# Shorter score products, the fold's last unit placed sooner, and the first feed-forward products at the end of attention

### What does this kernel compute?

```
h = layernorm(x) * (1 + ca) + sa
q = rmsnorm(rope(h @ Wq_c @ Wq_up))        # 16 heads of 128
k = rmsnorm(rope(h @ Wk));  v = h @ Wv     # one key/value head, window of 128 tokens
ck = rmsnorm(h.reshape(b, t/16, 16*512) @ W_comp)   # 64 compressed blocks a batch
c_out = softmax([q.ck/sqrt(D), sink], block end < position) @ ck
w_out = softmax([50*tanh(q.k/sqrt(D)/50), sink], within the window) @ v
x = x + ga * (((c_out + w_out) @ Wg by 4 groups) @ Wo)
h = layernorm(x) * (1 + cb) + sb
x = x + gb * down(silu(gate(h)) * up(h))   # hidden 1408, integer weights with scales
```

### Which lines change?

The diff has three parts. (A) The keys are laid out with the 192 local ones first, and a score matmul covers 192 + `g.blocks` columns. (B) Unit 3 of the fold is issued before the query product of group 3, ahead of its waits. (C) TensorE does 14 of the 16 matmuls of the first up and gate product at the end of the attention block; the first weights are converted after tail step 2; hfull gets a second buffer; the last tile's store is no longer waited for in the attention block, and the second chunk's rows are loaded before it.

```diff
-KEYS = NB + 3 * R
+LOCAL = 3 * R
+KEYS = LOCAL + NB
...
-    S_COMP, S_OLD, S_NEW, S_WINDOW = S[:, :, 0:NB], S[:, :, NB:NB + R], S[:, :, NB + P:NB + P + R], S[:, :, NB:NB + P]
+    S_COMP, S_OLD, S_NEW, S_WINDOW = S[:, :, LOCAL:KEYS], S[:, :, 0:R], S[:, :, P:P + R], S[:, :, 0:P]
...
+            if opening(g, 3):
+                units.unit(pe, 3)
             wait(pe, f"q_in{g.tile_slot}", g.loaded())
             wait(pe, "q_sc", g.n(1))
...
-            for c, f in ((0, 1), (1, 2), (3, 3)):
+            for c, f in ((0, 1), (1, 2)):
                 if opening(g, c):
                     units.unit(pe, f)
...
-                last = three(S[:, u, 0:KEYS], [(query_parts, (keys[:, 0], keys[:, 1]))])
+                seen = slice(0, LOCAL + g.blocks)
+                last = three(S[:, u, seen], [(query_parts, (keys[:, 0, seen], keys[:, 1, seen]))])
...
+        def first_products():
+            pe.wait_ge(hi_early, 1)
+            pe.wait_ge(norm["h_hi"], 2 * 2)
+            for w in (1, 0):
+                for k in range(KC):
+                    pe.wait_ge(norm["h_lo"], k + 1)
+                    if w == 0:
+                        pe.wait_ge(norm["h_hi"], 2 * KC)
+                    cols = slice(w * C + k * P, w * C + (k + 1) * P)
+                    for x in range(2 if k < KC - 1 else 1):
+                        pe.matmul(bank[w][:], w_hi[:, PLACE[0], cols], norm["hT"][0][:, x, k], start=(k == 0 and x == 0), stop=False)
...
-              after={2: first_transposes})
+              after={2: first_transposes, 4: first_products})
...
+            wait(act, "w_squared", PIECES * CUTS)
             for k in range(KC):
                 act.wait_ge(norm["tr_mm"], k + 1)
-                if k:
-                    act.wait_ge(norm["h_lo"], k)
-                for out in (norm["hT"][0][:, 0, k], norm["hfull"][:]):
+                if k >= 2:
+                    act.wait_ge(norm["h_lo"], k - 1)
+                for out in (norm["hT"][0][:, 0, k], full[k % 2]):
...
-              alone=EVERY, after={0: first_flag, 1: first_statistics, 2: first_normal, 3: first_low, 4: last_low, 5: first_weights})
+              alone=EVERY, after={0: first_flag, 1: first_statistics, 2: first_normal_and_weights, 3: first_low, 4: last_low})
...
-        for t in range(TILES - 3, TILES):
-            store(t, t % 2, t // 2)
...
+        store(TILES - 3, (TILES - 3) % 2)
+        stored((TILES - 3) % 2, (TILES - 3) // 2)
...
+        store(TILES - 2, (TILES - 2) % 2)
         sp.wait_ge(s["w_squared"], PIECES * CUTS)
         sp.wait_ge(s["q_sq"], GROUPS)
         load_ffn_chunk(sp, x_mid, xs_ffn, xs_in, 1)
+        store(TILES - 1, (TILES - 1) % 2)
...
+        for slot in range(2):
+            sp.wait_ge(mid_out[slot], 2 * 16 * (TILES // 2))
...
+                                if n == 0 and q < 2 and (k, q) != (KC - 1, 1):
+                                    continue
```

More of the change, by code:

```diff
@@ L142, in build_program @@
         hi_early = whole.enter_context(nc.semaphore("hi_early"))
+        mid_out = [whole.enter_context(nc.semaphore(f"mid_out{slot}")) for slot in range(2)]
         with ExitStack() as attn:
@@ L968, in attention_programs @@
     words = arena[:, 2 * EARLY * C - PIECE:]
+    full = arena[:, 2 * EARLY * C - W:], norm["hfull"][:]
     names = ("words_in w_squared flagged flag_mm consts q_mm q_sq q_ms q_rs q_sc q_r1 q_rope qT_mm qT_hi qT_lo "
@@ L973, in attention_programs @@
              "cv_mm ao_hi ao_lo wp_mm y_st x_done").split()
-    names += [f"{n}{slot}" for n in ("q_in", "rope_in", "k_in", "v_in", "x_in", "x_out") for slot in range(2)]
+    names += [f"{n}{slot}" for n in ("q_in", "rope_in", "k_in", "v_in", "x_in") for slot in range(2)]
     s = {n: sem("a_" + n) for n in names}
@@ L1403, in channel_low @@
             dve.wait_ge(norm["h_hi"], 2 * k + 2)
-            dve.tensor_tensor(norm["hT"][0][:, 1, k], norm["hfull"][:], norm["hT"][0][:, 0, k].bitcast(F32), ALU.subtract
+            dve.tensor_tensor(norm["hT"][0][:, 1, k], full[k % 2], norm["hT"][0][:, 0, k].bitcast(F32), ALU.subtract
                               ).then_inc(norm["h_lo"], 1)
@@ L1530, in load, with store, stored @@
             load_values(t, slot)
-        def store(t, slot, nth):
+        def store(t, slot):
             sp.wait_ge(s["x_done"], t + 1)
             for half in range(2):
-                sp.dma_start(token_rows(x_mid, t, half), x_t[half_rows(half), slot]).then_inc(s[f"x_out{slot}"], 16)
-            sp.wait_ge(s[f"x_out{slot}"], 2 * 16 * nth + 2 * 16)
+                sp.dma_start(token_rows(x_mid, t, half), x_t[half_rows(half), slot]).then_inc(mid_out[slot], 16)
+        def stored(slot, nth):
+            sp.wait_ge(mid_out[slot], 2 * 16 * nth + 2 * 16)
         def load_x(t, slot):
@@ L1553, in sync @@
         load(2, 0)
-        store(0, 0, 0)
+        store(0, 0)
+        stored(0, 0)
         load_x(2, 0)
@@ L1560, in sync @@
                 t = 2 * n + slot
-                store(2 * n + (slot - 3), 1 - slot, n + (slot - 3) // 2)
+                store(2 * n + (slot - 3), 1 - slot)
+                stored(1 - slot, n + (slot - 3) // 2)
                 load_x(2 * n + (slot - 1), 1 - slot)
@@ L1564, in sync @@
         load_ffn_chunk(sp, x_mid, xs_ffn, xs_in, 0)
-        for t in range(TILES - 3, TILES):
-            store(t, t % 2, t // 2)
-            if t == TILES - 3:
-                load_x(TILES - 1, (TILES - 1) % 2)
-                sp.wait_ge(words_out, 16 * PIECES)
-                sp.wait_ge(s["q_mm"], GROUPS)
-                for h in range(AHEAD_WEIGHTS):
-                    load_weights(sp, h, w_lo, wq_words, w_in)
+        store(TILES - 3, (TILES - 3) % 2)
+        stored((TILES - 3) % 2, (TILES - 3) // 2)
+        load_x(TILES - 1, (TILES - 1) % 2)
+        sp.wait_ge(words_out, 16 * PIECES)
+        sp.wait_ge(s["q_mm"], GROUPS)
+        for h in range(AHEAD_WEIGHTS):
+            load_weights(sp, h, w_lo, wq_words, w_in)
+        store(TILES - 2, (TILES - 2) % 2)
         sp.wait_ge(s["w_squared"], PIECES * CUTS)
@@ L1708, in chunks @@
                             for q, (a, x) in enumerate(passes):
+                                if n == 0 and q < 2 and (k, q) != (KC - 1, 1):
+                                    continue
                                 cols = slice(w * C + k * P, w * C + (k + 1) * P)
                                 last = pe.matmul(GU[2 * (n % 2) + w][:], parts[a][:, PLACE[h], cols], hT[c % 2][:, x, k],
-                                                 start=(k == 0 and q == 0), stop=(k == KC - 1 and q == len(passes) - 1))
+                                                 start=(n > 0 and k == 0 and q == 0), stop=(k == KC - 1 and q == len(passes) - 1))
                     last.then_inc(gu_mm, 1)
```

15 lines of the change are left out of this document (9 added, 6 removed).

### What does the profiler show before the change?

How to read it: one execution, slowest core, us unless ns; L and a number is a source line. 1 busy time by engine, 2 the same in 40 slices (tenths; PEclk the granted TensorE clock), 3 DMA queues, 4 the chain that set the end, 5 groups by cost and what they waited for, 6 DMA issues and landing times. The chain is left out here.

```text
span 956.1 us, 16637 instructions
## 1 busy us (share of the span) xinstructions
PE 884.0 (92%) x5022; PEld 761.0 (80%) x5022; DVE 660.9 (69%) x1256; ACT 573.5 (60%) x1565; POOL 561.8 (59%) x759
## 2 busy tenths in 40 slices
PE   4988899789999999998999999999589999999996
PEld 4977676578988888887888888888477788888885
DVE  4574569589989899999989899898646434332313
ACT  0545454568888888887888788886345423324221
POOL 0165100679999999998899999997123322222222
PEclk9799899889999999999999999999789999999999
DMA  8666669013224133241251422512080020020101
GB/s 272 216 208 242 219 226 301 28 31 112 77 75 144 54 113 97 75 135 46 61 166 53 141 58 66 169 63 77 25 327 1 1 88 1 1 88 1 45 1 45
DMA packets 64372, 99.18 MB, mean 104 GB/s; under 512 B 15920, under 2 KB 44080, under 8 KB 61360
## 3 DMA queue, kind: packets, MB, share of 16 engines
q1 hardware_dynamic: 52176, 70.55, 22.8%
q10 hardware_dynamic: 12128, 27.71, 8.1%
HBM read 80.55 MB, written 26.35 MB: 112 GB/s over the span
## 5 line engine op out<-in xcount | busy, mean ns | idle before, releaser
L1056 PE MATMUL banks<-fold,aoT 128*128 128x512 f32 x768 | 205.5, 403 | 2.2 <-DVE aoT L1276 2.2
L1854 POOL TENSOR_TENSOR gus<-arena,gus 128x512 fp32r<-128x512 f32 x43 | 64.8, 1508 | 183.9 <-ACT gus L1756 183.9
L1056 PEld LDWEIGHTS banks<-fold,aoT 128*128 128x128 f32 x768 | 136.7, 191 | 25.5 <-DVE aoT L1276 2.5
L1820 DVE SCALAR_TENSOR_TENSOR arena<-banks,sg,arena 128x512 f32<-128x512 f32 x44 | 33.0, 751 | 133.8 <-ACT arena L1751 133.8
L1056 PE MATMUL banks<-k_st,qT 128*128 128x256 f32 x768 | 108.0, 290 | 0.0
L1429 POOL TENSOR_TENSOR both<-pp,kons 64x512 fp32r<-64x512 f32 x64 | 103.8, 1621 | 3.8 <-ACT pp L1192 3.8
L1751 ACT ACTIVATE arena<-banks,sg 128x512 f32<-128x512 f32 x44 | 30.2, 687 | 125.5 <-PE banks L1710 125.4
L1710 PE MATMUL banks<-hT_even,w_hi 128*128 128x512 f32 x352 | 87.4, 400 | 12.5 <-issue 9.7
L1056 PEld LDWEIGHTS banks<-k_st,qT 128*128 128x128 f32 x768 | 96.2, 191 | 0.5 <-DVE qT L1321 0.5
L1674 PE MATMUL banks<-w_hi,gus 128*128 128x512 f32 x352 | 87.3, 390 | 1.9 <-DVE gus L1825 1.1
L1710 PEld LDWEIGHTS banks<-hT_even,w_hi 128*128 128x128 f32 x352 | 66.6, 192 | 28.1 <-issue 10.1
(11 more groups left out here) (196 smaller groups left out, 2049.6 us busy)
## 6 DMA issues: line engine op xcount, KB each, us to landing
arena<-in_wq_blocks ACTq DMA_DIRECT2D x8, 1056.0 KB, 4.9
wq_words<-in_wq_blocks ACTq DMA_DIRECT2D x8, 1056.0 KB, 7.2
w_lo<-wq_words SPq DMA_DIRECT2D x11, 768.0 KB, 9.4
go_raw<-in_w_go SPq DMA_DIRECT2D x16, 512.0 KB, 6.2
k_st<-k_parts SPq DMA_DIRECT2D x32, 192.0 KB, 2.8
arena<-in_L_attn_h SPq DMA_DIRECT2D x32, 128.0 KB, 4.5
comp_raw<-in_w_comp SPq DMA_DIRECT2D x16, 256.0 KB, 4.8
v_st<-v_parts SPq DMA_DIRECT2D x32, 128.0 KB, 2.1
```

The source lines that it names most:

```text
L1056: last = pe.matmul(out, lhs[a], rhs[b], start=start and q == 0 and u == 0, stop=stop and q == n - 1 and u == 2)
L1820: dve.scalar_tensor_tensor(gu[:, n % 2], GU[2 * (n % 2) + 1][:], sg[:, 1, h:h + 1], gu[:, n % 2], ALU.mult, ALU.mult).then_inc(gued, 1)
L1854: pool.tensor_tensor(gus[:, n % 2, 1], gu[:, n % 2], gus[:, n % 2, 0].bitcast(F32), ALU.subtract).then_inc(gu_lo, 1)
```

### How fast was the old version?

| what | value |
| --- | --- |
| median of three runs | 962.92 us (962.6 to 963.7) |
| the profiled execution: its own time | 957.84 us |
| its span | 956.1 us |
| TensorE matmuls, busy | 884.0 us, 92% |
| TensorE weight loads, busy | 761.0 us, 80% |
| VectorE, busy | 660.9 us, 69% |
| ScalarE, busy | 573.5 us, 60% |
| GpSimd, busy | 561.8 us, 59% |

### What did the forecast say?

TensorE was taken to bound attention, with idle time at its opening and at the seam. Short scores 1.8, early unit 3 4.9 and seam 7.1 sum to 13.8 us: median 962.92 becomes 949.1, range 944.8 to 953.6.

### What happened to the run time?

New time over old: 0.9864, so faster.

The changed kernel took 946.66 us in the median (four runs, 945.39 to 952.6) against 962.76 us of the kernel before (four runs, 957.93 to 963.7). The medians differ by 16.1 us. The ratio of the two, taken over all runs, is 0.9864, 95% interval 0.9828 to 0.9899: 13.1 us less, between 9.7 and 16.6. The profiled executions went from 957.84 to 945.57 us, their spans from 956.1 to 943.7, 12.4 us less.

What follows compares the result with a forecast made beforehand.

Steps and rivals of the forecast that it cites:

- Rival (1): Score matmuls: shortening them gives nothing, through a higher floor or GpSimd and VectorE taking all back; 950.9 us, chance 0.20.
- The floor: Score matmuls: a float32r matmul with its own weight load takes at least 0.112 us, however few its columns.
- Of the 3.7 us not all reaches the end: Short scores: of 3.7 us TensorE time saved, waits for GpSimd and VectorE take some; half, 1.8 us, was counted.
- The wait of rows 5: Attention, one group in four: TensorE waits for the probability block GpSimd scales, late after the residual's add.
- one group in four is lost for certain: Short scores: no gain in the group where TensorE waits for GpSimd; about another group lost as well.
- the second half-clock stretch: Opening of attention, 191.0 to 197.8 us: expected to recur; if it vanished, about 1.8 us more would come back.
- with 0.5 us to spare: End of attention: the weight conversions need 1.82 us and fit in VectorE's 2.37 us of idle time.
- (2): Score matmuls: no floor, every column counts and all of it reaches the end; 944.1 us, chance 0.07.
- (4): Score matmuls: narrow float32r matmuls cost 14 ns more each; 958.9 us, chance 0.05.
- (5): Scores of tiles 1 to 6: fewer columns lower the clock; 979.7 us with twelve falls, slower, chance 0.05.
- (3): Opening of attention: most of its gain is given back as ScalarE and VectorE meet the first tile's masks; 953.0, chance 0.06.
- (6): Whole change: each wait is replaced by an equal one, SyncE's or the barrier's; 962.9 us, chance 0.04.

Runs made afterwards that it cites:

- e1: Changed kernel with full 256-column score matmuls again, the other two parts kept: 948.69 us, ratio 0.9875 to the kernel before.
- e4: Changed kernel with TensorE's probability transposes put before the query product instead of behind it: 956.72 us, ratio 0.9953 to the kernel before.
- e7: Changed kernel with probability transposes before the query product, GpSimd's residual add behind its share of the probabilities, and full 256-column scores: 948.05 us.
- e8: Changed kernel with probability transposes before the query product and GpSimd's residual add cut into quarters, one in each of four groups: 939.41 us.
- e9: e8 with full 256-column score matmuls: 947.38 us, ratio 0.987 to the kernel before.
- e12: e9 with GpSimd's masked product moved behind the inverse root: 947.93 us, ratio 0.9849 to the kernel before.
- e5: Changed kernel with GpSimd's residual add moved behind its share of the probabilities, nothing else: 946.92 us, ratio 0.9867 to the kernel before.
- e11: e8 with ScalarE issuing its two loads of feed-forward words right after the squares: 940.48 us, ratio 0.9807 to the kernel before.
- e2: Kernel before with only unit 3 of the fold moved ahead of the waits of query product 3: 955.01 us, ratio 0.9943.
- e3: Changed kernel with short scores and early unit 3 undone, leaving the seam change alone: 953.32 us, ratio 0.9928 to the kernel before.

### Why was the prediction right, and where it was not?

**The time.** 949.1 forecast, 946.66 measured, inside the range; in the profiles 13.8 us forecast, 12.3 measured. The sum was nearer than its terms deserve, and part of that is luck. Rival (1), part A worth nothing, would put the profiled execution at 957.84 - 12.0 = 945.8 us, and it took 945.57. The median came out under the forecast only because the 5.1 us between profile and median, which I carried over, were 1.1 us after the change. In the profile the 1.8 us too many for part A and 0.4 too many for part C were met by 0.4 us too few for part B and 0.5 us at the last projection but one, where the clock happened to fall at another place.

**Part A, the failed step.** The floor was right: 0.112 forecast, 0.110 to 0.113 measured, and 240 columns cost as much as 208. The step that failed is "Of the 3.7 us not all reaches the end. ... I take half: 1.8 us." None reached it, as in rival (1), which I had given 0.20. I had taken TensorE for the bound since it was busy 49.68 of 50 us. What the runs show instead is a loop in which the scores are not: VectorE's scaled query, TensorE's query product and probability transposes, ScalarE's high part, then VectorE's list from the low part through the masked product and the logits up to the next scaled query. It lasts 7.4 to 7.65 us. The score products run beside its ScalarE and VectorE part; VectorE comes to the logits after they are done (224.4 and 225.51 us in the rows of part A). So 0.1 us less in the scores is 0.1 us more of wait (e1). The edit that takes the query product out of the loop gives groups of 7.33 us where nothing else holds them, TensorE's own work, and 7.43 with full scores (e4, e7). There part A is worth 0.1 us a group. What it would be worth over the whole of attention stays open: e8 against e9 also differs in the collisions, and e8 against e12 in GpSimd's order. Only the groups without waits price it cleanly, 7.33 against 7.43. The loop itself I read from the order of events in the timeline; that the scores are outside it is shown (e1), as is that the query product's place is part of it (e4); its other links were not each tested, and neither was how much of its length is VectorE's masked product beside GpSimd's.

**The wait of rows 5** was read rightly as GpSimd's, and "one group in four is lost for certain" was right as far as it went; moving the add (e5) got about half of it back. What holds the other half was not tested.

**Part B.** 4.9 forecast, 5.3 measured. Start, end and clock of unit 3 came as forecast (175.35 to 178.4 us at full clock), likewise the value product's wait for VectorE. That the second half-clock stretch would recur was right; it was shorter.

**Part C.** 7.1 forecast, 6.7 measured. Counted as in the forecast, from 676.63 + 2.8, the early products were done after 5.4 us (684.78) instead of 4.7, because VectorE's last low part and GpSimd's add ran into each other; barrier and flag 3.1 us instead of 2.9; then the same 4.34 us from silu to the down product. The clock stayed up, for which I had allowed 0.6 us of loss; in e1, e8, e9 and e11 it did not, so that is luck of this profile. That the conversions are hidden held, but not "with 0.5 us to spare": VectorE was done with them at 675.49 and ScalarE with the high part of aoT at 675.54, so 0.05 us were left.

**Rivals.** (2), (4) and (5) are out: width below 240 columns is free of gain and of loss, and the clock was 1.00 in the steady groups (200 to 640 us) and at the seam. (1) is what happened to part A. (3) and (6) are out by e2 and e3.

### What carries over to other kernels?

An engine that is busy 99% of the time by records that hold their latency need not set the pace: look for the shortest chain that closes on itself from one round to the next, and ask whether the operation that is made cheaper lies on it, before counting its columns. To find the loop, change the order of two operations rather than the size of one; and where two engines share something, a shift of a tenth of a microsecond in who starts first can cost ten times the saving.

### What did the runs show of the hardware?

- A float32r matmul of 240 columns or less behind its own load of 128 weight columns costs 0.110 to 0.113 us, of 256 columns 0.119.
- VectorE and GpSimd products with both inputs in SBUF hold each other up. When VectorE starts up to 0.15 us behind, its 0.69 us become 1.68 to 1.83 and GpSimd keeps its 1.29. When GpSimd starts 0.35 to 0.7 us behind, its 1.29 us become 1.72 to 1.76 and VectorE's 0.69 become 0.93 to 1.27. At the seam VectorE's low part took 0.98 us more beside GpSimd's add.
- Two DMA issues on ScalarE's queue leave it without work for 0.81 us (e8, the group at 279 us, which lasts 7.74 us); put behind the squares (e11) the same group lasts 7.42.
